# Expert stages of a macaron block: gathers issued earlier, half of the residual adds moved out of the scatter chain, and expert weights loaded with a bounded backlog

## The edit

SP loads the weights of group g only once gate and up weights of g-1 have landed, and its down weights once those of g-1 have; this holds from group 6 on. Group 4 also waits for `tok_col`, group 5 for the second gather. `tok_col` and `tok_row` get a semaphore each, and DVE makes the gather indices from `tok_col` alone, one shared-expert unit earlier. Unit 8 of the shared expert and the first `destinations` go behind the start of the groups; the store of quarters 0 and 1 goes behind gather 4. In f=0 the two accumulating DMAs are gone: the shared parts of quarters 2 and 3 stay in SBUF, attention adds them on DVE to what it loads, and stores the sum to HBM. In f=1 both are issued together behind scatter 12.

```diff
@@ -31,9 +31,9 @@
...
 XR = 4
-EARLY = 9
+EARLY = 8
 LATE_AT = 1
-ADD_AT = (7, 9)
+ADD_AT = 12
 HI = 96
@@ -145,7 +145,7 @@
...
             "mask_psum", "key_ready", "key_top", "key_rest", "cand", "cand_top", "cand_rest", "tok_ready"))
-        table_done, tok_stored, tok_loaded = sem("table_done"), sem("tok_stored"), sem("tok_loaded")
+        table_done, tok_stored, tok_loaded, row_loaded = (sem(n) for n in ("table_done", "tok_stored", "tok_loaded", "row_loaded"))
         src_ready, same_tmp, dup_cnt, dup_flag, dup_gap, dup_off, dst_sum, dst_ready = (sem(n) for n in (
@@ -155,6 +155,7 @@
...
         w_loaded = [sem(f"w_loaded{i}") for i in range(RING)]
+        wd_loaded = [sem(f"wd_loaded{i}") for i in range(RING)]
         gu_psum, ex_silu, ex_hid, hT_psum, hT_ready, down_psum, y_ready, same_ready, dedup_psum, sum_ready, scattered = (sem(n) for n in (
@@ -217,7 +218,7 @@
...
                     per = sum(1 for k in range(NG) if k % RING == g % RING)
-                    return 64 * (f * per + g // RING + 1)
+                    return 32 * (f * per + g // RING + 1)
 
@@ -248,21 +249,27 @@
...
                     def load_group(g, r):
+                        if g >= RING:
+                            sp.wait_ge(w_loaded[(g - 1) % RING], w_count(g - 1))
                         nc.sync.dma_start(wg[r][:, :, :, :], w_gate[bass.ds(g * GE, GE), :, :].rearrange(
...
                             "e (p k) i -> p e k i", k=KC)).then_inc(w_loaded[r], 16)
+                        if g >= RING:
+                            sp.wait_ge(wd_loaded[(g - 1) % RING], w_count(g - 1))
                         nc.sync.dma_start(wd[r][:, :, 0, :], w_down[bass.ds(g * GE, GE), 0:HI, :].rearrange(
-                            "e p d -> p e d")).then_inc(w_loaded[r], 16)
+                            "e p d -> p e d")).then_inc(wd_loaded[r], 16)
                         nc.sync.dma_start(wd[r][HI - HO:HI, :, 1, :], w_down[bass.ds(g * GE, GE), HI:FI, :].rearrange(
-                            "e p d -> p e d")).then_inc(w_loaded[r], 16)
+                            "e p d -> p e d")).then_inc(wd_loaded[r], 16)
 
...
                             sp.wait_ge(key_ready, 2 * (f + 1))
+                            sp.wait_ge(tok_loaded, 16 * (f + 1))
                         if g == RING - 1:
                             sp.wait_ge(table_done, 16 * (f + 1))
+                            sp.wait_ge(xg_loaded[1], xg_count(1))
                         if g >= RING:
@@ -288,7 +295,7 @@
...
                     pool.wait_ge(zero_done, 16)
-                    nc.gpsimd.dma_start(tok_row[:, :], slot_tok.broadcast_to([P, E * CAP])).then_inc(tok_loaded, 16)
+                    nc.gpsimd.dma_start(tok_row[:, :], slot_tok.broadcast_to([P, E * CAP])).then_inc(row_loaded, 16)
                     pool.wait_ge(src_ready, f + 1)
@@ -299,16 +306,17 @@
...
                         gather(g)
-                    for q in (0, 1):
-                        pool.wait_ge(sh_sum, 8 * f + 2 * q + 2)
-                        nc.gpsimd.dma_start(acc[4 * q * P:(4 * q + 4) * P, :].rearrange("(n p) d -> p n d", p=P),
-                                            x_sb[:, 4 * q:4 * q + 4, :]).then_inc(acc_init, 16)
-                    pool.wait_ge(acc_init, 64 * (f + 1))
                     for g in range(NG):
...
                             gather(g + XR)
+                        if g == 0:
+                            for q in (0, 1):
+                                pool.wait_ge(sh_sum, 8 * f + 2 * q + 2)
+                                nc.gpsimd.dma_start(acc[4 * q * P:(4 * q + 4) * P, :].rearrange("(n p) d -> p n d", p=P),
+                                                    x_sb[:, 4 * q:4 * q + 4, :]).then_inc(acc_init, 16)
+                            pool.wait_ge(acc_init, 64 * (f + 1))
                         pool.wait_ge(sum_ready, g0 + g + 1)
@@ -316,13 +324,13 @@
...
                             in_=yo[g % 2], in_offset=None, compute_op=ALU.add).then_inc(scattered, 16)
-                        if g in ADD_AT:
-                            q = 2 + ADD_AT.index(g)
-                            pool.wait_ge(sh_sum, 8 * f + 2 * q + 2)
+                        if f == 1 and g == ADD_AT:
+                            pool.wait_ge(sh_sum, 8 * f + 8)
                             pool.wait_ge(scattered, 16 * (g0 + g + 1))
-                            nc.gpsimd.dma_start(acc[4 * q * P:(4 * q + 4) * P, :].rearrange("(n p) d -> p n d", p=P),
-                                                x_sb[:, 4 * q:4 * q + 4, :], accum_op=ALU.add).then_inc(acc_added, 16)
-                            pool.wait_ge(acc_added, 16 * (2 * f + q - 1))
+                            for q in (2, 3):
+                                nc.gpsimd.dma_start(acc[4 * q * P:(4 * q + 4) * P, :].rearrange("(n p) d -> p n d", p=P),
+                                                    x_sb[:, 4 * q:4 * q + 4, :], accum_op=ALU.add).then_inc(acc_added, 16)
+                            pool.wait_ge(acc_added, 32)
                     pool.wait_ge(scattered, 16 * (g0 + NG))
@@ -397,7 +405,7 @@
...
                     for n in range(4):
-                        late[LATE_AT + 3 + n].append(lambda n=n: shared_down(2 + n // 2, n % 2))
+                        late[LATE_AT + 12 - EARLY + n].append(lambda n=n: shared_down(2 + n // 2, n % 2))
 
@@ -432,6 +440,7 @@
...
                             pe.wait_ge(y_ready, g0 + c)
+                        pe.wait_ge(wd_loaded[c % RING], w_count(c))
                         for j in range(2):
@@ -540,9 +549,9 @@
...
                                                 ALU.mult).then_inc(sh_hid, 1)
-                        if c == 2 and 1 <= q < 3:
-                            shared_sum(q - 1, 0)
-                            shared_sum(q - 1, 1)
+                        if u in (5, 7):
+                            shared_sum(u // 3 - 1, 0)
+                            shared_sum(u // 3 - 1, 1)
 
@@ -622,11 +631,10 @@
...
                     shared(5)
+                    dve.wait_ge(tok_loaded, 16 * (f + 1))
+                    nc.vector.tensor_copy(src_i[:, :], tok_col[:, :]).then_inc(src_ready, 1)
                     shared(6)
-                    dve.wait_ge(tok_loaded, 32 * (f + 1))
-                    nc.vector.tensor_copy(src_i[:, :], tok_col[:, :]).then_inc(src_ready, 1)
                     shared(7)
-                    shared(8)
                     dve.wait_ge(mask_psum, 2 * (f + 1))
@@ -636,6 +644,8 @@
...
 
+                        if n == 0:
+                            dve.wait_ge(row_loaded, 16 * (f + 1))
                         for g in range(4 * n, 4 * n + 4):
@@ -658,8 +668,6 @@
...
 
-                    destinations(0)
-
 
@@ -675,6 +683,8 @@
...
                     def outputs(c):
+                        if c == 0:
+                            dve.wait_ge(row_loaded, 16 * (f + 1))
                         nc.vector.tensor_scalar(same[c % 2], tok_row[:, c * P:(c + 1) * P],
@@ -690,14 +700,14 @@
...
                         outputs(c)
-                        if 1 <= c + 1 < 4:
-                            destinations(c + 1)
+                        if c % 2 == 0 and c < 8:
+                            destinations(c // 2)
                         n = c - LATE_AT
...
                             shared(EARLY + n)
-                        if c == 0:
+                        n -= 12 - EARLY
+                        if n == 0:
                             dve.wait_ge(acc_init, 64 * f + 64)
-                        n -= 3
                         if 0 <= n < 4:
@@ -718,6 +728,7 @@
...
         att_loaded = [sem(f"att_loaded{q}") for q in range(4)]
+        x_whole, x_kept = sem("x_whole"), sem("x_kept")
         seg_mask_set, half_set, pad_ready, rows_merged = sem("seg_mask_set"), sem("half_set"), sem("pad_ready"), sem("rows_merged")
@@ -750,6 +761,7 @@
...
                 x_back = addend[H % 2].rearrange("p n a v -> p n (a v)")
+                x_part = x_back
                 mem0 = sb(scope, "mem0", [P, B, MV])
@@ -772,7 +784,7 @@
...
                     for q in range(4):
-                        nc.sync.dma_start(x_sb[:, 4 * q:4 * q + 4, :],
+                        nc.sync.dma_start((x_sb if q < 2 else x_part)[:, 4 * q:4 * q + 4, :],
                                           acc1[4 * q * P:(4 * q + 4) * P, :].rearrange("(n p) d -> p n d", p=P)
@@ -788,6 +800,10 @@
...
                         load_qkv(r, r)
+                    for q in (2, 3):
+                        sp.wait_ge(x_whole, q - 1)
+                        nc.sync.dma_start(acc1[4 * q * P:(4 * q + 4) * P, :].rearrange("(n p) d -> p n d", p=P),
+                                          x_sb[:, 4 * q:4 * q + 4, :]).then_inc(x_kept, 16)
                     sp.wait_ge(beta_ready, 2)
@@ -818,6 +834,7 @@
...
                     sp.wait_ge(out_ready, 2 * NSEG * (H - 1))
+                    sp.wait_ge(x_kept, 32)
```

(7 more changed lines are left out.)

## What the kernel has to compute

```python
def moe(x, gate_w, w_gate, w_up, w_down):            # E=64 experts, K=6, H=256, I=176, CAP=32
    scores = softmax(x @ gate_w.T); topk_w, topk_i = top_k(scores, 6)
    # each expert takes its first 32 tokens, in order of token number
    buf = zeros((E, CAP + 1, H)).at[flat_i, slot].set(x[token_ids])
    g = einsum('ech,ehi->eci', buf, w_gate); u = einsum('ech,ehi->eci', buf, w_up)
    y = einsum('eci,eih->ech', silu(g) * u, w_down)
    return (y[flat_i, slot] * (flat_w * valid)[:, None]).reshape(T, K, H).sum(axis=1)

def ffn(h):                                          # h: 2048 tokens x 256, f32
    return moe(h) + (silu(h @ sw_gate) * (h @ sw_up)) @ sw_down

x = x + 0.5 * ffn(layernorm(x))
x = x + attention(layernorm(x))                      # 16 heads, segments of 64, memory
x = x + 0.5 * ffn(layernorm(x))
```

## Baseline

| | |
|---|---|
| time, median of 3 | 1402.11 us (1396.61 to 1402.66) |
| the profiled execution: its time | 1401.98 us |
| its span | 1400.2 us, mean granted TensorE clock 0.907 |
| busy over the span | PE 82%, DVE 56%, ACT 41%, POOL 35% |
| chain that ended last, largest share | DMA out_x<-keys,dst_i (the scatters of f=1) 6.6%, all within the last 150 us |
| scatters of f=0, first and last issued at | 96.6 and 233.8 us |
| scatters of f=1, first and last issued at | 1249.9 and 1392.5 us |
| PE busy in 1320 to 1340 us | 4.72 of 20 us, at 245 GB/s of DMA |
| DMA in 1380 to 1400 us | 25 GB/s |

### Its profile

How to read it: one execution, slowest core, us unless ns; L and a number is a source line. 1 busy time by engine, 2 the same in 40 slices (tenths; PEclk the granted TensorE clock), 3 DMA queues, 4 the chain that set the end, 5 groups by cost and what they waited for, 6 DMA issues and landing times. The chain is left out here.

```text
span 1400.2 us, 25557 instructions
## 1 busy us (share of the span) xinstructions
PE 1148.3 (82%) x9364; PEld 925.4 (66%) x9364; DVE 790.5 (56%) x2318; ACT 573.5 (41%) x1560; POOL 493.9 (35%) x658
## 2 busy tenths in 40 slices
PE   5967533467999999999999999999999765978524
PEld 4535312346888888888888888888888644535312
DVE  6652101646777777777777777777777316752101
ACT  3111101434655555555556555556555313111101
POOL 0022222023554445445444544454445300022222
PEclk9979756698999999999999999999999876988856
DMA  9969952400000000001000000000000219969952
GB/s 288 294 181 285 261 102 37 140 1 16 16 2 20 21 1 21 20 1 20 20 6 15 20 17 4 21 20 2 20 6 1 64 53 278 268 192 264 244 109 33
DMA packets 101036, 118.50 MB, mean 85 GB/s; under 512 B 5665, under 2 KB 96817, under 8 KB 100657
## 3 DMA queue, kind: packets, MB, share of 16 engines
q1 hardware_dynamic: 89968, 93.76, 25.5%
q0 software_dynamic: 10944, 23.11, 6.8%
HBM read 98.99 MB, written 17.86 MB: 83 GB/s over the span
## 5 line engine op out<-in xcount | busy, mean ns | idle before, releaser
L844 POOL TENSOR_TENSOR addend<-vraw,nb_head 64x512 f32<-64x512 f32 x128 | 163.6, 1278 | 199.3 <-ACT vraw L1142 194.3
L1156 ACT COPY mem<-bank 128x258 f32<-128x258 f32 x240 | 90.0, 375 | 306.6 <-PE bank L1017 286.1
L1007 PE MATMUL bank<-mem,sg_kq 128*128 128x129 f32 x1024 | 168.4, 287 | 5.7 <-ACT mem L1156 5.5
L1017 PE MATMUL bank<-outs,pad 128*128 128x129 f32 x960 | 155.8, 285 | 7.2 <-DVE outs L1319 7.1
L1319 DVE SCALAR_TENSOR_TENSOR outs<-bank,rden,addend 128x128 f32<-128x128 f32 x512 | 156.5, 347 | 9.2 <-DVE rden L1314 0.3
L870 POOL COPY outs<-outs 64x256 f32<-64x256 f32 x128 | 50.3, 393 | 301.2 <-DVE outs L1319 299.5
L1017 PEld LDWEIGHTS bank<-outs,pad 128*128 128x128 f32 x960 | 136.6, 193 | 26.6 <-issue 11.0
L1007 PEld LDWEIGHTS bank<-mem,sg_kq 128*128 128x128 f32 x1024 | 139.9, 194 | 16.1 <-ACT mem L1156 10.0
L944 PE MATMUL bank<-wv,xnT 128*128 128x128 f32 x1024 | 144.9, 276 | 3.2 <-DVE addend L1302 3.2
L862 POOL TENSOR_TENSOR pad<-neg_sk,own_half 128x256 f32<-128x256 f32 x240 | 142.0, 608 | 4.7
L1038 PE MATMUL bank<-wo,x_sb 128*128 128x256 f32 x512 | 140.4, 385 | 1.3 <-ACT x_sb L1162 1.3
(11 more groups left out here) (171 smaller groups left out, 2156.9 us busy)
## 6 DMA issues: line engine op xcount, KB each, us to landing
wg<-in_w_gate SPq DMA_DIRECT2D x24, 704.0 KB, 11.3
wu<-in_w_up SPq DMA_DIRECT2D x24, 704.0 KB, 12.7
wd<-in_w_down SPq DMA_DIRECT2D x24, 384.0 KB, 12.4
wd<-in_w_down SPq DMA_DIRECT2D x24, 320.0 KB, 13.7
dispatch_table<-xw POOLq DMA_DIRECT2D x2, 2560.0 KB, 13.6
ffn_sum<-x_sb POOLq DMA_DIRECT2D x6, 512.0 KB, 6.4
out_x<-x_sb POOLq DMA_DIRECT2D x6, 512.0 KB, 6.4
route<-in_w_gate SPq DMA_DIRECT2D x4, 704.0 KB, 12.1
```

The costliest lines, as they stand in the source:

```text
L844: nc.gpsimd.tensor_tensor(addend[r][rows, t0:t0 + 4, half, :], vraw[rows, :, :], nb_head[r][rows, :].unsqueeze(1).broadcast_to([SEG, 4, DV ...
L1007: mm = nc.tensor.matmul(bank[3][:, b * BM:b * BM + MV], sg_kq[r][:, b * (NT // 2) + s // 2, (s % 2) * P:(s % 2 + 1) * P], state[:, b, :], ...
L1017: mm = nc.tensor.matmul(bank[4][:, b * BM:b * BM + MV], pad[s % PADS][:, b, :], outs[s % 4][:, b, :], start=(s == 0 and b == 0), stop=True ...
L1156: nc.scalar.copy(mem[:, :, :], bank[4][:, :].rearrange("p (b c) -> p b c", c=BM)[:, :, 0:MV]).then_inc(mem_ready, 1)
```

## A guess before measuring

The prediction took POOL's serial chain of scatters, not an engine, to bound the kernel where the change acts. Its terms, 27 (f=0) - 3 (attention) + 25 (f=1) + 3 (pacing) = 52 us, gave 1350 us, range 1332 to 1376.

## Timing with the edit

New time over old: 0.9647, so faster.

The changed kernel takes 1347.72 us (median of 4, 1345.2 to 1353.49) beside 1399.36 us for the kernel before on the same chip: ratio 0.9647, 95% interval 0.9588 to 0.9706. It is faster by about 50 us: 51.6 us between the medians, 49.4 us by the ratio.

What follows compares the result with a forecast made beforehand.

Steps and rivals of the forecast that it cites:

- the serial chain of scatters: Where the change acts, POOL's scatters bound the kernel, not an engine: about 9.1 us each while weights stream, 3.8 us in a quiet tail.
- The adds: Scatter chain: in f=0 both adds leave, about 12 us each; in f=1 one pair stays behind scatter 12, 8 us allowed.
- my 12 + 12 + 4 us: f=0: first add about 12 us, second with late gather and PE refill another 12, groups starting some 4 us earlier.
- 3 us back in attention: Attention takes back about 3 us: two DVE adds of 1,024 elements a row and a layernorm needing all quarters.
- the 26 I had allowed: f=1 scatter chain: both adds cost about 26 us now, of which 8 us were allowed for the pair behind scatter 12.
- The early gathers: Front of the stages: groups start some 4 us earlier in f=0; dropping the row broadcast wait saves about 7 us in f=1.
- Pacing: Weight stream: one group outstanding instead of about one and a half takes 0 to 1 us off each scatter; 3 us counted.
- the stream's pace to be unchanged: Under pacing the weight stream was expected to end about when it does now, with slack before the last groups.
- The risk that I named: Paced loads wait at full latency, about 15 us a group instead of 9, ending about 1425 us; slower by over 0.5%: 0.04.

## Looking back

### Why the prediction was right, and which of its steps was not

The main cause of the gain is that the chain of scatters, one at a time, lost what made it long. Moving the accumulating adds of 512 KB, alone (two out of f=0, two of f=1 behind scatter 12), took the kernel from 1398.45 to 1371.20 us (ratio 0.9815); bounding the backlog of weights to about one group took it further to 1352.21 us (0.9672); the earlier gathers brought the rest, to 1347.72 us (0.9647). By the ratios that is about 26, 20 and 3.5 us. The last two depend on their order: with the gathers added first they brought about 12 us (to 1363.48 us, 0.9732) and pacing then another 12.

**What bounds the stages.** The prediction named the serial chain of scatters, about 9 us each under the stream of weights and 3.8 us in the quiet tail. Right while weights stream: of the first ten scatters of f=1 in the changed kernel nine waited last for the landing of the one before, 47.5 us of idle POOL, and taking the adds out of this chain, alone, made the kernel 26 us faster. The limit is near another one: with at most 1,408 KB of weights outstanding the scatters landed sooner, but PE stood 40.8 us in f=1 ahead of its gate and up matmuls until their weights were there, and the kernel took 1387.39 us.

**The adds.** The mechanism was right and its size too large. I had 23 us for f=0 (my 12 + 12 + 4 us make 28 with the earlier start, and I wrote 27), 18 us for f=1 and 3 us back in attention, 38 us together; the two measurements, alone and on top of the rest, gave 26 and 25 us. With the adds alone, the profiled execution has 20.9 us less from scatter 7 to scatter 15 in f=0, near what I had, but only 13.6 us less in f=1. There scatters 7 to 10 fell from 46.7 to 27.5 us, 19.2 us and not the 26 I had allowed, for the scatters there still go under the stream, 9.4 and 9.3 and 8.7 us apart; the stretch behind scatter 10, with the pair of adds now behind scatter 12, grew by 5.6 us. Attention's start grew by more than the 3 us I estimated: from the last scatter of f=0 to the first normed tile it was 254.76 - 233.84 = 20.9 us before and 229.26 - 203.27 = 26.0 us after. The layernorm waits for the whole sum, and the two adds on DVE are 1.23 us each. But from the last scatter of f=0 to the store of the slots in f=1 only 2.1 us more remained in the changed kernel and 3.6 us with the adds alone, so the estimate of 3 us for attention stands.

**The early gathers.** The prediction gave them 4 us in f=0 and 7 us in f=1. With this part undone the kernel took 1352.21 us, so on top of pacing it is worth about 3.5 us, less than the interval resolves. Without pacing it brought 7.7 us by the medians and 11.6 us by the ratios, the 11 us forecast, but not by the way forecast: the first scatter was hardly earlier there either. The indices did come some 10 us earlier in f=1, by the shorter wait that I had read off, but the first scatter went out 34.8 instead of 35.3 us after the store of the slots. A new wait took its place: the output rows of quarters 0 and 1 are stored behind gather 4, and scatter 0 stood 9.24 us for them. With these stores back behind gather 3 scatter 0 went out 28.8 us after the store of the slots, and the kernel took 1341.15 us. The step that I left out was to ask, of the first scatter, for all that it waits for, and not just for its gather.

**Pacing.** This is the step that failed: "I expect it to take little off a scatter, 0 to 1 us each", in all 3 us. Undone, it cost 12 us by the ratio and 16 us by the median (1363.48 us, ratio 0.9732); added to the moved adds alone it brought 20 us. The size for one scatter was nearly right: the median landing fell from 8.6 to 8.0 us in f=0 and from 8.8 to 7.5 us in f=1. The total was not, for some 20 scatters of the chain go under the stream, and 0 to 1 us each is up to 20 us. I also held the stream's pace to be unchanged. In f=1 it went from 9.7 to 8.6 us a group; in f=0 it hardly changed (280 and 286 GB/s over 50 us). With at most 1,408 KB outstanding instead of 2,112 KB the landings fell on to 4.5 and 5.6 us. The risk that I named, a stream that waits at full latency for its own predecessors, is real, but one step of pacing further on: at this smaller bound a group took 12.5 us, PE waited for weights, and the kernel took 1387.39 us. What in the backlog makes a scatter land later stays open, as the smaller bound also left the DMA engines idle for part of the time.

**The sum.** 38 + 11 + 3 = 52 us was forecast and 26 + 3.5 + 20 = 49.5 us measured, by the ratios and in the order adds, pacing, gathers; in the order adds, gathers, pacing it is 26 + 12 + 12. In both the total was near by luck, because the adds were sized too large by 12 us and pacing too small by 9 to 17 us.

The Trainium skill's page "DMA: Bandwidth & Descriptors", section "Queues, rings and completion order", states that each DMA engine takes turns, packet by packet, between the queues for which it has work. By that rule a scatter is slowed by whether the weights' queue has work, more than by how deep it is. The share of time that packets of the weights' queue took, in 50 us of f=1, was 94.4% unpaced, 91.1% paced and 62.4% with at most 1,408 KB outstanding. The step to 5.6 us agrees with the rule, the queue being empty part of the time. The step from 8.8 to 7.5 us came at nearly the same share, so it is not what the rule alone leads to.

### What to carry to other kernels

When a chain of small dependent DMAs runs beside a stream of large loads, look at how much of the stream is outstanding: hold it to the least at which its consumer never waits, and find that point by two settings, for here a bound of one group (2,112 KB) was worth 12 to 20 us and a bound of 1,408 KB lost 40 against it. Multiply even a small gain per link by the number of links before calling it small. Measure two parts that act on the same stream together and apart, for what the second brings depends on the first. Bulk transfers do not belong between links of such a chain, when they can be merged behind the stream or folded into a later load. After making an input of the chain early, list every wait of the chain's first link; the latest of the others is the new start.

### What the runs showed of the hardware that was not expected

In f=1 fewer loads outstanding made the stream of weights itself faster: in 50 us beside scatters and gathers, all queues together moved 284 GB/s paced and 259 GB/s unpaced.

```profile
DMA packets 11486, 14.21 MB, mean 284 GB/s; under 512 B 577, under 2 KB 11290, under 8 KB 11482
```

```profile
DMA packets 10444, 12.94 MB, mean 259 GB/s; under 512 B 520, under 2 KB 10260, under 8 KB 10440
```

In f=0 the same comparison gives 286 and 280 GB/s, hardly a difference. SP's issue of one load mostly took 2 to 3 us in f=1 without pacing, and in the kernel before up to 5.59 us; with pacing it took 0.3 to 0.5 us for nearly all of the paced groups. Why the total rate was lower with the deeper backlog in f=1 was not tried by itself and stays open.
